# Loading the gate and up weights from ScalarE's queue, and the last residual add of the block moved from GpSimd to VectorE

## The diff under test

The two DMAs that read the f16 copies of the gate and the up weights are issued by ScalarE and no longer by SyncE. Their waits are the same, and they take the place in ScalarE's program that they had in the order of emission. The load of the down weights stays with SyncE. The last residual add of each tile is done by VectorE and no longer by GpSimd.

```diff
@@ load_gu @@
         conv_gu_by_buf[buf] = None
         sem = "dwg%d" % buf
-        k.emit("sync", lambda e, e_i=e_i, b=buf: e.dma_start(
+        k.emit("act", lambda e, e_i=e_i, b=buf: e.dma_start(
             out=wg_sb[:, b, :, :].rearrange("p a b -> p (a b)"), in_=scrg[e_i]),
             waits=waits + later(conv_gu_store[e_i]), inc=(sem, 16))
-        lu = k.emit("sync", lambda e, e_i=e_i, b=buf: e.dma_start(
+        lu = k.emit("act", lambda e, e_i=e_i, b=buf: e.dma_start(
             out=wu_sb[:, b, :, :].rearrange("p a b -> p (a b)"), in_=scru[e_i]), inc=(sem, 16))
         return lu
@@ end of a block, for each tile tq @@
                 out=z2t[:, 0, :], in0=aps[:, 0, :], scalar1=mvs[:, 3, tq, 0:1],
                 scalar2=rstds[:, 3, tq:tq + 1], op0=ALU.subtract, op1=ALU.mult),
                 waits=later(rs_m), drain_before=True, inc=True)
-            x3m = k.emit("gp", lambda e, tq=tq: e.tensor_tensor(
+            x3m = k.emit("dve", lambda e, tq=tq: e.tensor_tensor(
                 out=x_tm[:, tq, :], in0=x_tm[:, tq, :], in1=z2t[:, 0, :], op=ALU.add),
                 waits=later(ts_m), drain_before=True, inc=True)
             prev_x3 = x3m
```

## The program it belongs to

```python
def _layernorm(x, axis=-1, eps=1e-5):
    m = jnp.mean(x, axis=axis, keepdims=True)
    v = jnp.var(x, axis=axis, keepdims=True)
    return (x - m) / jnp.sqrt(v + eps)

def attn(x, w_qkv, b_qkv, w_o, b_o):      # x rolled by -64 before, by 64 after
    qkv = x.reshape(-1, 128, 1024) @ w_qkv + b_qkv    # 16 heads of 64
    a = einsum('nhqd,nhkd->nhqk', q, k) / sqrt(64)
    # masked between the two halves of a window: each 64 tokens see themselves
    return einsum('nhqk,nhkd->nhqd', softmax(a), v) @ w_o + b_o

def ffn(x, ...):                          # 16 experts of width 512, top 2
    r = sigmoid(x @ gate_w + gate_b)
    val, idx = top_k(r, 2);  val = val / sum(val)
    mlp = lambda wg, wu, wd: (silu(x @ wg) * (x @ wu)) @ wd
    return x + mlp(shared) + sum(val * mlp(expert idx))

x = x + _layernorm(attn(_layernorm(x)))
x = x + _layernorm(ffn(_layernorm(x)))    # x: 8 x 4096 x 1024, f32
```

## Where the time went without the edit

| What | Value |
|---|---|
| time, median of 2 runs | 5053.57 us (5045.84 to 5061.29) |
| profiled execution, its own time | 5049.02 us |
| its span on the slowest core | 5047.5 us |
| spans of the 8 cores | 5017.0 to 5047.5 us |
| TensorE matmul busy | 3724.3 us (74%) |
| VectorE busy | 1515.3 us (30%) |
| ScalarE busy | 858.6 us (17%) |
| GpSimd busy | 200.3 us (4%) |
| granted TensorE clock, mean of the core | 0.855 |
| moved by DMA | 688.81 MB, mean 136 GB/s |

### Its profile

How to read it: one execution, slowest core, us unless ns; L and a number is a source line. 1 busy time by engine, 2 the same in 40 slices (tenths; PEclk the granted TensorE clock), 3 DMA queues, 4 the chain that set the end, 5 groups by cost and what they waited for, 6 DMA issues and landing times.

```text
span 5047.5 us, 69285 instructions; the slowest of 8 cores (5017.0 to 5047.5 us)
## 1 busy us (share of the span) xinstructions
PE 3724.3 (74%) x22032; PEld 2022.2 (40%) x22032; DVE 1515.3 (30%) x3684; ACT 858.6 (17%) x2069; POOL 200.3 (4%) x160
## 2 busy tenths in 40 slices
PE   0474554599579859949966985995797598499688
PEld 0232222255245425424533542552454254245355
DVE  0420111422332242342234234224323423422332
ACT  0210000211211121121122112112111211211111
POOL 0000001000000000000000000000000000000000
PEclk9787777799789969969987996997899699699779
DMA  9067777055135306503521540451353065045246
GB/s 184 1 134 166 180 167 179 10 182 196 64 110 212 129 25 218 192 17 144 212 96 67 213 171 12 180 196 63 116 214 121 27 218 193 14 149 207 91 165 219
DMA packets 137920, 688.81 MB, mean 136 GB/s; under 512 B 11744, under 2 KB 46560, under 8 KB 65776
## 3 DMA queue, kind: packets, MB, share of 16 engines
q1 hardware_dynamic: 89792, 621.96, 34.1%
q0 software_dynamic: 47792, 62.43, 8.3%
HBM read 676.51 MB, written 70.25 MB: 148 GB/s over the span
## 4 chain that ended last, share of the span: by engine, by line
PE 61%; DMA 10%; DVE 10%; issue 5%; DVEq 5%; ACT 4%; another core or an unknown queue 2%; POOL 1%; ACTq 0%; SPq 0%; POOLq 0%
PE PSA L769 17%; PE PSA L786 17%; PE PSA L828 16%; PE PSA L444 5%; DVEq L89 5%; DMA wu_sb<-ewu 5%; DMA wd_sb<-ewd 3%; DVE psb L537 2%; PE PSA L474 2%; ACT psb L522 2%; DMA scru<-wu_sb 2%; PE PSA L646 1%; DMA scrd<-wd_sb 1%; POOL x_tm L938 1%
## 5 line engine op out<-in xcount | busy, mean ns | idle before, releaser
L769 PE MATMUL PSA<-z_fm,wg_sb 128*128 128x384 f16 (+1 forms) x5984 | 1055.4, 337 | 227.2 <-DMA wu_sb<-ewu 195.9
L797 DVE TENSOR_TENSOR us<-PSA,slabA 128x384 f16<-128x384 f32 (+1 forms) x704 | 384.1, 546 | 2287.0 <-PE PSA L786 2287.0
L828 PE MATMUL PSA<-wd_sb,hs 128*128 128x512 f16 x4352 | 995.3, 386 | 57.7 <-DMA wd_sb<-ewd 57.7
L786 PE MATMUL PSA<-z_fm,wu_sb 128*128 128x384 f16 (+1 forms) x5984 | 981.9, 322 | 9.7 <-DVE us L794 9.2
L769 PEld LDWEIGHTS PSA<-z_fm,wg_sb 128*128 128x128 f16 x5984 | 603.1, 102 | 670.4 <-issue 327.4
L786 PEld LDWEIGHTS PSA<-z_fm,wu_sb 128*128 128x128 f16 x5984 | 580.8, 98 | 381.9 <-issue 26.6
L774 ACT ACTIVATE gs<-PSA 128x384 f16<-128x384 f32 (+1 forms) x748 | 356.1, 480 | 2178.2 <-PE PSA L769 2177.5
L828 PEld LDWEIGHTS PSA<-wd_sb,hs 128*128 128x128 f16 x4352 | 431.3, 99 | 574.6 <-issue 104.2
L410 PE MATMUL PSA<-ids,z_tm 128*128 128x128 f16 x512 | 63.6, 287 | 540.9 <-DVE z_fm L418 244.1
L550 PE MATMUL PSA<-ids,psb 128*128 128x128 f16 x256 | 41.4, 297 | 350.1 <-DVE psb L537 350.1
L807 DVE TENSOR_TENSOR hs<-gs,us 128x384 f16<-128x384 f16 (+1 forms) x748 | 263.6, 352 | 61.7 <-issue 3.6
(11 more groups left out here) (88 smaller groups left out, 1634.7 us busy)
## 6 DMA issues: line engine op xcount, KB each, us to landing
wg_sb<-scrg SPq DMA_DIRECT2D x170, 1024.0 KB, 6.7
wu_sb<-scru SPq DMA_DIRECT2D x170, 1024.0 KB, 9.1
wd_sb<-scrd SPq DMA_DIRECT2D x170, 1024.0 KB, 7.1
scrg<-wg_sb SPq DMA_DIRECT2D x17, 1024.0 KB, 4.0
scru<-wu_sb SPq DMA_DIRECT2D x17, 1024.0 KB, 6.7
scrd<-wd_sb SPq DMA_DIRECT2D x17, 1024.0 KB, 4.6
wg_sb<-ewg POOLq DMA_DIRECT2D x16, 1024.0 KB, 11.5
wu_sb<-ewu POOLq DMA_DIRECT2D x16, 1024.0 KB, 15.7
```

The costliest lines, as they stand in the source:

```text
L769: last = e.matmul(PS[:, b, 0:ST], wg_sb[:, wb_i, kc, 128 * i:128 * i + 128], z1_fm[:, kc, 0:ST], start=(kc == 0), stop=(kc == 7))
L786: last = e.matmul(PS[:, b, 0:ST], wu_sb[:, wb_i, kc, 128 * i:128 * i + 128], z1_fm[:, kc, 0:ST], start=(kc == 0), stop=(kc == 7))
L797: em = k.emit("dve", lambda e, i=i, b=b, hp_=eidx % 2, eidx=eidx, ST=ST: e.tensor_tensor(out=us[:, hp_, i, 0:ST], in0=PS[:, b, 0:ST], in1= ...
L828: last = e.matmul(PS[:, bb, :], hs[:, hp_, i, 128 * tq:128 * tq + 128], wd_sb[:, wb_i, i, 512 * jh:512 * jh + 512], start=(first and i == ...
```

## Expected

TensorE bounds the expert loop, idling at block ends until VectorE copies the next input. Saving 28 us, giving 13 back and ending 1 us sooner nets about 16 us: 5038 us, range 5018 to 5066.

## Measured

Change in run time: -0.51%.

| | before | after |
|---|---|---|
| time, median | 5053.0 us (10 runs) | 5026.4 us (11 runs) |
| profiled execution, its own time | 5049.0 us | 5020.6 us |
| spans of the 8 cores | 5017.0 to 5047.5 us | 5004.8 to 5019.1 us |
| granted clock, slowest core | 0.855 | 0.860 |

The ratio is 0.9949, with a 95% interval from 0.9938 to 0.996: the change makes the kernel 26 us faster (20 to 31). The forecast was 5038 us, 16 us less than before, with 5018 to 5066 as its range.

The account below looks back on a forecast made before the run.

Parts of the forecast that it names:

- The end of the program: At the program's very last residual add, on VectorE instead of GpSimd: the program ends 1 us sooner.
- The path at the end of a block: Between a block's tiles, the step falls from 2.76 to 1.43 us, saving 1.33 us 21 times: 28 us.
- the last tile's add: At ten block boundaries VectorE adds before the next input's copies, 1.23 plus 0.1 us each: 13 us back.
- The loads: Gate and up weight loads per expert: 0.32 and 0.43 us of ScalarE issuing, holding up nothing, so no term.
- The strongest rival: In the experts, ScalarE's issues hold TensorE 0.75 us, 170 times: 128 us, 5166 us; 5% for slower by over 2%.
- net, about 16 us saved: Whole kernel: 28 us saved at hand-overs, 13 us given back at boundaries, 1 us sooner at the end.

## Looking back

### Why the prediction was right, and what it left out

The main cause of the gain is the add's move to VectorE. With that move alone the cores took 5014.0 us instead of 5034.6; with the two loads alone on ScalarE's queue they took 5035.8. The move shortens the chain of layer norms and adds behind which TensorE waits between two blocks: from a block's last down matmul to the next block's first qkv matmul it was 234.4 us over ten boundaries and is 221.0. The end of the program is 3.6 us shorter. Some 6 us more, in the qkv and wo matmuls behind the boundaries, come from TensorE's granted clock, which the forecast did not have.

**The path at the end of a block: right, to 0.1 us.** The forecast had the hand-over from one tile's normalisation to the next tile's first step fall from 2.76 to 1.43 us; it fell to 1.42. It had the last tile's add, harmless on GpSimd, come in front of the copies of the next block's input for 1.33 us; from the start of the last normalisation to the first copy it was 0.72 us and is 2.05. Over ten boundaries the two make 26.6 - 13.3 = 13.3 us, and the traces have 234.4 - 221.0 = 13.4. Each term was also measured by itself: with VectorE adding for all tiles but the last the boundaries sum to 206.8 us (27.6 less than before), with VectorE adding for the last tile alone to 247.4 (13.0 more).

**The loads: right, no term.** The forecast had them cost nothing. ScalarE issues both in about 0.8 us, between its last silu of one expert and the first of the next, while TensorE does a down projection of 5.18 us. TensorE's waits for silu stayed at 28 to 30 us over the program. The loads land a little earlier, as the lists of DMA issues show, before and after (median us from issue to landing, last):

```profile
wg_sb<-scrg SPq DMA_DIRECT2D x170, 1024.0 KB, 6.7
wu_sb<-scru SPq DMA_DIRECT2D x170, 1024.0 KB, 9.1
```

```profile
wg_sb<-scrg ACTq DMA_DIRECT2D x170, 1024.0 KB, 6.2
wu_sb<-scru ACTq DMA_DIRECT2D x170, 1024.0 KB, 8.6
```

Half a microsecond each, and no matmul waits for these loads, so it is worth nothing. The Trainium skill, page "Trainium Kernel Development and Optimization", section "Key Constraints", says that DMAs from all the queues share the same 16 engines and that a second issuer saves only issue time. By that rule no gain was to be had here, and the run with the loads alone agrees.

**The strongest rival: it did not happen.** It was that the issues would hold TensorE for 0.75 us 170 times, 5166 us. Not one of these 128 us is in the traces: from the first gate to the last down matmul of the ten later blocks, it was 2788.5 us and is 2788.7.

**The end of the program: under-sized.** The forecast had 1.33 us for one hand-over and 1 us for the last add; the traces have 3.6 (21.4 to 17.8). The step from the first to the second of the last two tiles fell from 10.14 to 8.44 us, since the wait for GpSimd's add, 2.76 us at the boundaries, was 3.12 there; and the stretch from the start of the last normalisation to the end of the program from 8.84 to 6.83. Of these 2.01 us the add's duration is 1.1; GpSimd started it 0.4 us later after the normalisation than VectorE does, and about half a microsecond less lies behind it.

**What was left out: the clock after the restart.** The forecast's "net, about 16 us saved" held every matmul behind the boundary at its old duration. In the profiled executions 8.0 us more went in qkv, attention and wo (7.3 on the six cores that had no other disturbance of the clock). While TensorE waits at a boundary its granted clock falls to 0.50 (1.2 GHz), and it returns to 1.00 (2.4 GHz) only some microseconds after TensorE has restarted, in the middle of the qkv matmuls. Windows of 2 us around one restart, before (first L444 at 1302.8) and after (at 1300.4); the last three numbers of a line are the granted clock, the DMA share and GB/s, the first with (x) are matmuls; L444 are the first 128 qkv matmuls of a block:

```profile
1303.00:1305.00 2.00, 2.00 (x7) 0.88 (x6) 0.00 (x0) 0.00 (x0) 0.00 (x0) 0.50 1.00 385
1305.00:1307.00 2.00, 2.00 (x8) 0.95 (x7) 0.00 (x0) 0.58 (x1) 0.00 (x0) 0.50 0.76 305
1307.00:1309.00 2.00, 2.00 (x14) 1.20 (x13) 0.00 (x0) 0.58 (x1) 0.00 (x0) 0.98 0.03 12
```

```profile
1301.00:1303.00 2.00, 2.00 (x9) 1.00 (x8) 0.00 (x0) 0.00 (x0) 0.00 (x0) 0.58 0.28 100
1303.00:1305.00 2.00, 2.00 (x14) 1.22 (x13) 0.00 (x0) 1.16 (x2) 0.00 (x0) 1.00 0.00 0
```

Before, TensorE ran 7 and 8 matmuls per 2 us for over 4 us; after, the clock was up 2.3 us into them. The 128 matmuls of L444 took 23.03 us there before and 22.07 after. The two are tied closely: over the first nine boundaries of all cores and both kernels L444 took 20.9 us and another 0.49 for each microsecond until the clock was back. Over the first nine boundaries of core 5 the clock came back 4.1 us after the first L444 before (2.7 to 4.8), and 3.0 us after it with the change (seven of them at 2.3 to 2.6, the other two 4.5 and 5.5). A microsecond less at half speed saves half a microsecond, and nine such boundaries give about 5 us. The tenth goes the other way (back after 2.2 us before and 4.5 after, mean of the cores, 0.7 us more in L444). L444 by itself has 3.8 of qkv's 4.1 us.

That this hangs on when TensorE restarts, and not on GpSimd or on a shorter boundary as such, is borne out by three runs. With all adds on VectorE and an idle one put in to bring the boundary back to its old length, qkv went from 318.5 us back to 322.5, with GpSimd doing no add. With the boundary shorter still (last add on GpSimd), qkv was 321.3 us, nearly the value of before, the clock coming back 3.5 us into L444. With the last add alone on VectorE, and the boundary longer than before, it was 321.2, and within that one execution core 7 had 327.5 us, the clock coming back 4.1 to 5.4 us into its L444, while core 5, with the same boundaries to 0.3 us, had 317.4, the clock coming back after 2.2 to 3.5. So what a shorter boundary gives behind it, even its sign, hung on the moment of the restart and could not be read from the boundary's length; that it was a gain here is luck. The Trainium skill, page "TensorE: Matmul & The Clock Gate", part "The HAM clock gate", says that the point of change depends on where the first matmul happens to fall; the traces agree in that the delay after the first L444 varied, but over more than the ±500 ns that the page gives: from 2.2 to 6.0 us from boundary to boundary.

In wo it is the clock as well. On the six undisturbed cores the granted clock was 0.50 for 48.1 us of the wo stages before and for 42.8 after; half of that difference is the 2.7 us by which wo shrank (125.5 to 122.8). With the adds alone it was 44.4 us at 0.50 (wo 123.6), with the second add 47.0 (wo 124.9).

**What stays open.** Why the clock was up sooner in wo was not followed, nor the 1.0 us in attention. The cores' spans give 20 us, in the profiled executions (5034.3 to 5014.5) and for the adds alone; the time of the slowest core gives 26 with an interval that begins at 20. In the profile, the stages that changed sum to 25.0 us less, and the first block, which has none of the adds, took 5.0 us more and scatters by that much. The slowest core of the profile before, 13 us above the mean of the eight, is also one of the two that had the clock of 0.81 in the last block. The kernel before, measured with the experiments, had a mean core span of 5034.6 us on one chip and 5039.7 on another, and the full change was measured apart from them, so these means do not settle the rest. Nor was it tried at what restart the clock comes back soonest.

### What to carry to other kernels

When an elementwise step sits in a serial chain of several tiles, its engine is chosen position by position: the fast engine where the next step waits for it, the idle engine where the fast one has other work on the path. Here the best of the runs was neither kernel: with VectorE adding for all tiles of a block but the last, the cores took 5005.5 us against 5014.0 with all adds on VectorE. Moving DMA issues off an engine that was not holding anything up was neither gain nor loss (5035.8 against 5034.6 us), with a gap of microseconds in the new issuer's work at that place. And microseconds that appear in stages a change does not touch call for a look at the granted clock there before they are credited to it.

### What the runs showed of the hardware

- Shortening a TensorE gap by 1.4 us saved up to another 1.0 us in the matmuls behind it (L444 from 23.03 to 22.07 us), and a cut of 1.3 us more gave part of that back (qkv from 318.5 to 321.3 us over ten blocks). Savings ahead of a restart were not one to one.
- L444 took 20.9 us plus 0.49 us for each microsecond from its first matmul until the granted clock went from 0.50 to 1.00, and cores of one execution with equal gaps differed by 10 us in qkv over ten blocks (317.4 and 327.5 us).
- A residual add of 128 x 1024 in f32 took VectorE 1.23 us and, in a chain, about 0.2 us of hand-over within the engine (1.42 in all). On GpSimd it took 2.34 us and about 0.4 us for the two hand-overs (2.76 in all).
